# Rounding the normalised input to eight-bit precision: bit mask, clamp and subtraction in place of ScalarE's absolute value

## The edit

ScalarE makes one scaled copy (QY) of the normalised input and no absolute value. VectorE takes the absolute value by a bit mask, clamps QY and the absolute value, and adds the two with one scaled operation; the second of its old operations, the subtraction, goes to GpSimd, in place of GpSimd's clamp. Apart from that, in the blocks 0 to 8 ScalarE scales the fourth query head (heads 3 to 6), and VectorE three heads in place of four.

```diff
--- before.py
+++ after.py
@@ -168,7 +168,6 @@
         CR = sb("CR", [128, 512])
         QM = [sb(f"QM{i}", [128, 512], BF16) for i in range(2)]
         scq = sb("scq", [128, 4, 2])
-        scn = sb("scn", [128, 4, 2])
         csc = sb("csc", [128, 4, 2])
 
         early = ExitStack()
@@ -225,7 +224,7 @@
 
 
         s_zv = sem("zv")
-        s_qturn, s_lnt, s_qm, s_qs, s_q = (sem(n) for n in ("qturn", "lnt", "qm", "qs", "q"))
+        s_qturn, s_lnt, s_qy, s_qs, s_q = (sem(n) for n in ("qturn", "lnt", "qy", "qs", "q"))
 
         s_c, s_ch, s_ctx = (sem(n) for n in ("c", "ch", "ctx"))
 
@@ -303,6 +302,9 @@
         def raw_scores(i):
 
             return SS if i + 4 < ONE_BLOCK else B1
+
+        def scaled_heads(i):
+            return 3 if i < 9 else 4
 
         def quad_at(n):
 
@@ -533,10 +535,10 @@
             if turned:
                 pe.wait_ge(s_lnt, turned)
             for h in range(heads(i // NB)):
-                if h == 4:
+                if h == scaled_heads(i):
                     pe.wait_ge(s_mulk, i + 1)
-                    if i + 4 <= NB:
-                        pe.wait_ge(s_vb, i + 4)
+                if h == 4 and i + 4 <= NB:
+                    pe.wait_ge(s_vb, i + 4)
                 o = 128 * (0, 0, 0, 0, 1, 0, 2)[h]
                 dst = B1[:, 128 * h:128 * h + 128] if h < 4 else B2[:, o:o + 128]
                 t = pe.transpose(dst, QN[i % 4][:, 128 * h:128 * h + 128], identf[:])
@@ -669,7 +671,7 @@
             for c, bank in ((0, B1), (1, B2)):
                 a.wait_ge(s_qturn, 2 * q4 + c + 1)
                 if q4 and c == 0:
-                    a.wait_ge(s_qm, 8 * q4)
+                    a.wait_ge(s_qy, 8 * q4)
                 a.activation(LNT[:, c], bank[:], ACT.Identity, bias=col("ln_b", c), scale=col("ln_w", c)).then_inc(s_lnt, 1)
 
         def act_quad_scale(a, q4, n):
@@ -680,10 +682,7 @@
                 a.wait_ge(s_sc, 1)
             if i >= 3:
                 a.wait_ge(s_qs, i - 2)
-            a.activation(QY[i % 3][:], LNT[:, c], ACT.Copy, scale=scn[:, k, c:c + 1])
-            if i >= 2:
-                a.wait_ge(s_qs, i - 1)
-            a.activation(QM[i % 2][:], LNT[:, c], ACT.Abs, scale=scq[:, k, c:c + 1]).then_inc(s_qm, 1)
+            a.activation(QY[i % 3][:], LNT[:, c], ACT.Copy, scale=scq[:, k, c:c + 1]).then_inc(s_qy, 1)
 
         def act_context(a, i):
             q4, c = divmod(i, 2)
@@ -731,7 +730,7 @@
             j, h = divmod(i, 2)
             if h == 0:
                 a.wait_ge(s_rstd, j + 1)
-            for k in range(4, heads(i // NB)):
+            for k in range(scaled_heads(i), heads(i // NB)):
                 q = QN[i % 4][:, 128 * k:128 * k + 128]
                 t = a.activation(q, q, ACT.Copy, scale=yy[j % 2][:, h, k:k + 1])
             t.then_inc(s_mulk, 1)
@@ -840,12 +839,15 @@
 
             i = 8 * q4 + n
             y, m, s_ = QY[i % 3], QM[i % 2], QS[i % 2]
-            v.wait_ge(s_qm, i + 1)
+            v.wait_ge(s_qy, i + 1)
             if i >= 2:
                 v.wait_ge(s_q, i - 1)
-            v.scalar_tensor_tensor(out=s_[:], in0=m[:], scalar=QMIN, in1=y[:], op0=ALU.max, op1=ALU.add).then_inc(*vs.up())
-            v.wait_ge(*vs.at())
-            v.scalar_tensor_tensor(out=s_[:], in0=m[:], scalar=QMIN, in1=s_[:], op0=ALU.max, op1=ALU.subtract).then_inc(s_qs, 1)
+            v.tensor_scalar(m[:].bitcast(U16), y[:].bitcast(U16), 0x7FFF, None, ALU.bitwise_and).then_inc(*vs.up())
+            v.tensor_scalar(y[:], y[:], QMAX, -QMAX, ALU.min, ALU.max)
+            v.wait_ge(*vs.at())
+            v.tensor_scalar(m[:], m[:], QMIN, QMAX, ALU.max, ALU.min).then_inc(*vs.up())
+            v.wait_ge(*vs.at())
+            v.scalar_tensor_tensor(out=s_[:], in0=y[:], scalar=1.0 / TWO20, in1=m[:], op0=ALU.mult, op1=ALU.add).then_inc(s_qs, 1)
 
         def dve_variances(v, q4):
             v.wait_ge(s_x[q4], 16)
@@ -895,7 +897,8 @@
             y, q = yy[j % 2], QN[i % 4][:].rearrange("p (h d) -> p h d", d=128)
             if h == 0:
                 v.wait_ge(s_rstd, j + 1)
-            v.tensor_tensor(q[:, 0:4], q[:, 0:4], y[:, h, 0:4].unsqueeze(2).broadcast_to([128, 4, 128]),
+            n = scaled_heads(i)
+            v.tensor_tensor(q[:, 0:n], q[:, 0:n], y[:, h, 0:n].unsqueeze(2).broadcast_to([128, n, 128]),
                             ALU.mult).then_inc(s_mul, 1)
 
         def dve_values_scaled(v, i):
@@ -940,7 +943,6 @@
                 v.reciprocal(scq[:, k, :], sm[:, AT[kinds[k]]:AT[kinds[k]] + 2]).then_inc(*vs.up())
             v.wait_ge(*vs.at())
             for k in range(4):
-                v.tensor_scalar(scn[:, k, :], scq[:, k, :], -1.0, None, ALU.mult).then_inc(*vs.up())
                 v.tensor_scalar(csc[:, k, :], sm[:, AT[kinds[k]]:AT[kinds[k]] + 2], col(scales[k]), None, ALU.mult)
             v.wait_ge(*vs.at())
             v.tensor_scalar(scq[:], scq[:], TWO20, None, ALU.mult).then_inc(s_sc, 1)
@@ -1011,7 +1013,7 @@
             p.wait_ge(s_qs, i + 1)
             if n == 0:
                 p.wait_ge(s_lnt, 2 * q4 + 2)
-            p.tensor_scalar(dst, QS[i % 2][:], 448.0, -448.0, ALU.min, ALU.max).then_inc(s_q, 1)
+            p.tensor_tensor(dst, QS[i % 2][:], QM[i % 2][:], ALU.subtract).then_inc(s_q, 1)
 
         def pool_context(p, i):
             q4, c = divmod(i, 2)
```

## The program it belongs to

```python
def _div_clamp_fp8(x, scale):
    y = jnp.clip(x.astype(jnp.float32) / scale, -FP8_MAX, FP8_MAX)   # FP8_MAX = 448
    y = y.astype(jnp.bfloat16).astype(jnp.float32)
    return _fp8_roundtrip(y)                                         # to float8_e4m3fn and back
...
ln_out = _ln(hidden_states, ln_w, ln_b)
q = _fp8_linear_pertensor(ln_out, wq, wq_scale, q_in_scale).reshape(b, s, g, hpg, d)
q = _ln(q, qln_w, qln_b)
k = _fp8_linear_pertensor(ln_out, wk, wk_scale, k_in_scale).reshape(b, s, g, d)
k = _ln(k, kln_w, kln_b)
v = _fp8_linear_pertensor(ln_out, wv, wv_scale, v_in_scale).reshape(b, s, g, d)
core = _gqa(q, k, v).reshape(b, s, nh * d)
qx = _fp8_linear_pertensor(ln_out, wqx, wqx_scale, qx_in_scale).reshape(b, s, g, hpg, d)
qx = _ln(qx, qxln_w, qxln_b)
...
```

## Baseline

| what | value |
|---|---|
| time, median of 3 runs | 1316.26 us (1315.24 to 1320.13) |
| the profiled execution's own time | 1319.29 us |
| its span in the trace | 1317.5 us |
| granted TensorE clock, mean of the span | 0.986 |
| PE busy | 1237.3 us (94%) |
| DVE busy | 1100.4 us (84%) |
| ACT busy | 982.3 us (75%) |
| POOL busy | 705.5 us (54%) |
| L898 DVE, the query heads scaled, 128x512 f32 | 993 ns each, x128 |
| L736 ACT, one head scaled, 128x128 f32 | 415 ns each, x256 |
| L928 DVE, YS from Y and M, 128x512 | 693 ns each, x128 |

### Its profile

One profiled execution on the slowest core, in us unless ns is written; L12 is line 12 of the kernel. 1 busy time (PEld: TensorE's weight loads), 2 busy tenths in 40 slices (PEclk: granted clock), 3 DMA queues, 4 the chain that ended last, 5 costly groups with the idle time before them and its releaser, 6 DMA issues.

```text
span 1317.5 us, 28707 instructions
## 1 busy us (share of the span) xinstructions
PE 1237.3 (94%) x10612; PEld 1089.1 (83%) x10612; DVE 1100.4 (84%) x2220; ACT 982.3 (75%) x2186; POOL 705.5 (54%) x614
## 2 busy tenths in 40 slices
PE   1688999999999999999999999999999999998998
PEld 1578899999999999999999999987877545555998
DVE  8989879999989999989999988986666768876654
ACT  5799788789987889898789897755433456674775
POOL 5667555656656657556565564433210346664585
PEclk9989999999999999999999999999999999998999
DMA  4222332231132321223321111221186703125762
GB/s 149 83 73 68 97 93 77 75 92 50 56 87 63 96 76 48 71 76 74 89 66 43 34 37 28 75 75 39 29 150 149 148 27 74 47 98 188 254 230 78
DMA packets 117513, 114.02 MB, mean 87 GB/s; under 512 B 12411, under 2 KB 102491, under 8 KB 116768
## 3 DMA queue, kind: packets, MB, share of 16 engines
q1 hardware_dynamic: 115152, 106.11, 29.3%
q0 software_dynamic: 2048, 6.05, 1.3%
q10 hardware_dynamic: 176, 0.04, 0.0%
HBM read 80.20 MB, written 32.00 MB: 85 GB/s over the span
## 4 chain that ended last, share of the span: by engine, by line
PE 75%; DVE 11%; ACT 5%; DMA 3%; issue 3%; POOL 2%; SPq 0%; POOLq 0%; DVEq 0%; ACTq 0%
PE PC L599 8%; PE PO L581 7%; PE SS L565 7%; PE B L542 5%; PE PA L498 4%; PE PA L500 4%; PE B L1319 3%; PE B L1850 2%; PE PA L512 2%; PE PA L511 2%; PE PC L589 2%; PE PA L510 2%; PE PO L1300 2%; PE B L555 2%; PE PA L523 2%
## 5 line engine op out<-in xcount | busy, mean ns | idle before, releaser
L1093 POOL TENSOR_TENSOR RB<-YS,M 128x512 bf16<-128x512 f32 x128 | 162.5, 1270 | 309.7 <-DVE YS L928 309.7
L718 ACT ACTIVATE QT<-B,sm 128x256 f32<-128x256 f32 x256 | 131.9, 571 | 43.5 <-PE B L542 43.4
L498 PE MATMUL PA<-WH,XQ 128*128 128x256 f32 x512 | 140.4, 306 | 17.4 <-DVE WL L874 13.3
L1088 POOL TENSOR_TENSOR yy<-vv,half 128x14 f32<-128x14 f32 (+1 forms) x64 | 148.4, 2318 | 5.3
L565 PE MATMUL SS<-QT,KT 128*128 128x256 f32 x512 | 132.9, 382 | 3.1 <-DVE mx L878 3.1
L500 PE MATMUL PA<-WL,XQ 128*128 128x256 f32 x512 | 129.6, 285 | 0.0
L741 ACT ACTIVATE PPP<-SS 128x512 f32<-128x512 f32 x128 | 77.7, 607 | 68.7 <-PE SS L568 68.6
L898 DVE TENSOR_TENSOR QN<-QN,yy 128x512 f32<-128x512 f32 x128 | 127.1, 993 | 0.8 <-POOL yy L1088 0.8
L890 DVE TENSOR_REDUCE vv<-SQ 128x7 f32<-128x896 f32 (+1 forms) x128 | 120.7, 943 | 0.4 <-ACT SQ L764 0.3
L498 PEld LDWEIGHTS PA<-WH,XQ 128*128 128x128 f32 x512 | 98.7, 193 | 18.9 <-DVE WL L874 13.7
L542 PE MATMUL B<-identf,QN 128*128 128x128 f32 x768 | 106.2, 275 | 2.0 <-ACT LNT L673 1.0
(11 more groups left out here) (369 smaller groups left out, 4148.4 us busy)
## 6 DMA issues: line engine op xcount, KB each, us to landing
W<-in_w SPq DMA_DIRECT2D x16, 1024.0 KB
XK<-xk_d SPq DMA_DIRECT2D x24, 512.0 KB, 4.3
V<-v_d SPq DMA_DIRECT2D x112, 64.0 KB
v_d<-VST SPq DMA_DIRECT2D x48, 128.0 KB, 2.3
Q<-qsc SPq DMA_DIRECT2D x8, 768.0 KB, 10.2
WR<-in_wprojT SPq DMA_DIRECT2D x16, 256.0 KB, 3.0
xk_d<-XK SPq DMA_DIRECT2D x8, 512.0 KB, 3.9
kt_d<-KT SPq DMA_DIRECT2D x64, 64.0 KB, 1.7
```

What stands on the lines that cost most here:

```text
L498: pe.matmul(PA[:, 256 * k:256 * k + 256], XQ[:, k, c, bs], wh[:, c, 256 * k:256 * k + 256], start=c == 0, stop=False)
L718: a.activation(QT[i % 2][:, o:o + 256], B1[:, o:o + 256], ACT.Identity, bias=col(n + "b"), scale=col(n + "w"))
L1088: p.tensor_tensor(yy[j % 2][:, :, 0:n], v_, half[:, 0:2 * n].rearrange("p (h k) -> p h k", h=2), ALU.pow).then_inc(s_rstd, 1)
L1093: p.tensor_tensor(RB[i % 2][:], YS[:], M[:], ALU.subtract).then_inc(s_rb, 1)
```

## Expected

VectorE and ScalarE were taken to share the limit over the first 120 us or so. A prologue 2 us slower, 1.5 us gained in the loop, then nothing or 0.1 us a step lost: about +1 us, 1317 us, range 1310 to 1323.

## Measured

The kernel now needs 0.71% more time.

The changed kernel takes 1326.39 us (median of 6 runs, 1325.17 to 1329.62), beside 1317.0 us before (6 runs, 1315.24 to 1320.13). The ratio is 1.0071, with a 95% interval of 1.0053 to 1.009: 9.4 us slower. The profiled execution took 1329.62 us, its span is 1327.9 us, and the granted TensorE clock was 0.980 of full speed over the span. ScalarE's busy time fell from 982.3 to 965.4 us, VectorE's rose from 1100.4 to 1117.0 us and GpSimd's from 705.5 to 716.3 us.

What follows compares the result with a forecast made beforehand.

Steps and rivals of the forecast that it cites:

- GpSimd has 6.5 us free in 20 and should absorb the longer operation: GpSimd, roundings: trading a clamp of 0.86 us for a subtraction of 1.28 us fits its free time, costing nothing.
- One VectorE operation of 0.69 us becomes three of 0.29 us, with one more wait: VectorE, each rounding: 0.19 us more, some 0.25 us with one more wait on itself.
- The prologue, eight roundings, 2 us slower: Prologue, limited by VectorE: 8 roundings at 0.25 us more each, 2 us slower.
- Three or four steps of the loop before 90 us: Loop before 90 us, VectorE at 92%: ScalarE's relief gains about 0.4 us a step, 1.5 us in all.
- ScalarE's relief is worth nothing, for VectorE is at 98%: Loop where VectorE is at 98%: no gain from ScalarE's relief, or 0.1 us a step lost.
- faster rival: Loop: VectorE's records hold waits that vanish with ScalarE's relief, 0.8 us over nine steps, near 1309 us; faster 0.13.
- The strongest way to be slower: Roundings: GpSimd's longer subtractions stretch most of 96 new VectorE operations by 0.1 us, near 1327 us; slower 0.14.
- The fourth head on ScalarE gives VectorE 0.25 us a step: Loop, steps 3 to 11: ScalarE takes one head, and VectorE's smaller scaling returns 0.25 us a step.

## Review

### Why the prediction missed

The forecast was no real difference, 1317 us in a range of 1310 to 1323; the kernel took 1326.4 us against 1317.0, 0.7% slower (interval 0.5 to 0.9%).

The main cause is GpSimd's subtraction. It reads two tiles of 512 elements per partition and takes 1.16 us where the clamp that it replaced takes 0.61 us, and VectorE, which limits this stretch, waits while it runs: in a pair of roundings whose clamp on VectorE starts 0.04 us after the subtraction, that clamp takes 1.27 us for 0.28. With the clamp put back and all else of the change kept, the kernel took 1312.0 us: 14.4 us less than the changed kernel. Of the 13.1 us by which the profiled executions of these two differ at the 31st rounding, 8.6 are in VectorE's roundings, 4.1 in its other instructions, and 0.4 in idle time. With only a longer two-input operation put on GpSimd in the kernel before, 7.8 us were lost. Within the 32 roundings VectorE's waits grew from 10.3 to 25.5 us (68.1 us of VectorE's time beside 52.9, of which 42.6 are work in both).

Step by step:

- **GpSimd has 6.5 us free in 20 and should absorb the longer operation.** This step failed. That GpSimd has free time says whether GpSimd becomes the limit, not whether its operation holds up VectorE. The stretching of VectorE's operations beside GpSimd's was named only as a rival and stands at nothing in the sum. With GpSimd still busier than in the changed kernel, by a power over 128x2 elements ahead of the old clamp, the kernel took 1316.9 us: occupation alone cost 4.9 us against the 1312.0 us (6.6 us by the ratios), so the subtraction as VectorE's neighbour costs the greater part of the 14.4. The operation itself was priced at 0.42 us longer than the clamp and is 0.55 us longer.
- **One VectorE operation of 0.69 us becomes three of 0.29 us, with one more wait: 0.25 us more per rounding.** The term was mis-sized: undisturbed, a rounding takes VectorE 1.32 us before and 1.33 us after. The records of 0.29 us overlap, for the next short operation starts 0.20 us after the one before it (39.35, 39.55, 39.75). The mean of a record is more than what the instruction costs its engine.
- **The prologue, eight roundings, 2 us slower.** It was 4.5 us slower: the ninth rounding starts at 46.9 us beside 42.3 us. With GpSimd's clamp put back it starts at 43.0 us, 0.7 us later than before, so the work on VectorE alone was worth less than the 2 us.
- **Three or four steps of the loop before 90 us, where VectorE has room, gain 0.4 us each.** In the first three steps nothing is gained: the changed kernel loses another 3.0 us there (the 15th rounding starts at 68.4 beside 60.9 us), and with GpSimd's clamp put back 1.7 us are still lost (63.2 us).
- **After that ScalarE's relief is worth nothing, for VectorE is at 98%.** The changed kernel does not show the relief: ScalarE's busy time from 90 to 110 us falls from 20.00 to 14.56 us, and VectorE stays at 19.52. But the kernel before had waits of VectorE to give. With GpSimd's clamp put back the relief pays: from the 15th to the 31st rounding the kernel before takes 70.7 us (60.9 to 131.6), that one 64.1 us (63.2 to 127.3) and the changed kernel 72.1 us. The gaps between VectorE's records sum to 6.9 us in the first and 2.9 us in the second, and the chain of waits of the kernel before spends a fifth of the time from 60 to 131 us in ScalarE's two activations of the roundings (10.3% and 9.8%). So this step failed too: relieving ScalarE, with one head less on VectorE, was worth 0.8 us a step once VectorE did not have to wait for GpSimd. The forecast had this only as its faster rival.
- **The strongest way to be slower: GpSimd's longer subtractions stretch 96 short operations by 0.1 us, 1327 us.** This is the mechanism that came true, with a chance of 0.14 for any clearly slower time. Its price of 9.6 us agrees with the measured 9.4 us by luck: VectorE's waits in the roundings grew by 15.2 us, and the rest of the change, which alone gained 4.8 us, gave part of it back. The shape was wrong as well: not each short operation is stretched a little, but the one that meets the subtraction by about 1 us, once in most pairs. What the prediction lacked was the look at one pair in the timeline of before, where VectorE's second addition took 0.98 us for 0.69 beside GpSimd's clamp: 0.3 us a pair was already being paid.
- **The fourth head on ScalarE gives VectorE 0.25 us a step.** With VectorE scaling four heads again the kernel took 1329.2 us, 2.8 us more by the medians (0.25 times nine steps is 2.3 us), with overlapping intervals; by VectorE's shortest records the head is worth 0.13 us a step. It is no cause of the loss.

TensorE's granted clock was lower in places in the changed kernel (0.83 beside 0.96 from 90 to 110 us), but VectorE sat idle for TensorE's results only 0.6 us from 15 to 150 us, so the loss did not come that way.

The Trainium skill, page "SBUF — State Buffer", section "Who interferes with whom", says that VectorE in a two-port mode and GpSimd exclude each other for a whole instruction, whoever starts first, and that VectorE with two inputs from SBUF contends with a GpSimd instruction that reads SBUF. For streaming operations the traces agree: VectorE's clamp (whose mode the trace does not name) ended 0.15 us after GpSimd's subtraction, its two-input addition waited in the same way (1.41 us for 0.69), and GpSimd behind VectorE's addition waited too (0.99 us for 0.61). For GpSimd's power over 2 elements they do not: VectorE's clamp, begun 0.04 us after it, took 0.30 us, beside 0.28 us undisturbed.

### What to carry to other kernels

Where VectorE is the limit, an operation moved to GpSimd is not free because GpSimd has idle time: ask which VectorE operation will run beside it, and take the wait from one pair in the timeline, here 0.55 us more for each 0.55 us by which GpSimd's operation is longer. Price an engine's operations by the distance of their starts in an undisturbed stretch, not by the mean of their records, which overlap and hold waits. Look at every operation of the limiting engine that the new neighbour can meet, not only at those of the change: here another 4.1 us were lost in them. A busy share near 100% that holds waits is slack for whoever removes the waits: the same change with a short GpSimd operation gained 4.8 us and lost 9.4 us with a long one.

### What was not expected of the hardware

- On GpSimd 512 elements per partition from f32 took 0.61 us as a clamp with one input, 1.03 us as an addition of one f32 tile to itself, and 1.15 us as a subtraction of a bf16 tile from an f32 tile, each at its shortest.
- A power on GpSimd over 128x2 takes 0.69 us and over 128x4 1.01 us, and VectorE's short operations beside it take 0.28 to 0.31 us; so time for which GpSimd is recorded busy is not always time in which it holds up VectorE.
- Putting the two roundings of a step apart on VectorE left the sum of their times as it was (67.6 beside 68.1 us), since another GpSimd operation of 2.45 us met the clamp instead.
- TensorE's granted clock from 45 to 60 us was 0.79 of full speed (a mixture of its levels of 1.2 and 2.4 GHz) in the changed kernel and 1.00 before. Ahead of it TensorE had been busy for 0.08 us from 15 to 30 us, beside 1.73 us before, and for 7.16 us from 30 to 45 us, beside 9.91 us. VectorE's chain of work, and not TensorE, limited this stretch (VectorE was busy 14.79 of the 15 us), so no part of the loss is put down to the clock.
